# Cross attention in a pipeline of slots: the product with V for two pairs at once, and a new order of projection and residual

## The edit

The product with V (weigh) is done in the odd slots alone, for the pair of the slot before and of the slot itself, and the ring of probability tiles grows from 6 to 8. In slot 7 the output projection moves from ahead of the transposed scores to behind the product with V. On VectorE the residual of slot 0 moves behind the maxima of that slot. The bias matmul of the output projection gets 128 rows instead of 3 (the added ones are zero). V is held with 17 instead of 32 columns per head, and a product still reads 32 columns, the last 15 of them those of the next head. The sign of the shift is put on by ScalarE's copy and no longer by VectorE.

```diff
--- before.py
+++ after.py
@@ -46,8 +46,9 @@
 STACK = len(STACK_Q) * DK
 SHIFT = 2
 OUT = 2 * DK
+VCOL = DK + 1
 TILE = 512
-RING = 6
+RING = 8
 LATE = 4
 
 
@@ -145,6 +146,7 @@
             sp.dma_start(keep["sin"][:], dram["sin"]).then_inc(consts_in, 16)
             sp.dma_start(keep["band"][:], dram["band"]).then_inc(consts_in, 16)
 
+            sp.wait_ge(ones_set, 3)
             sp.wait_ge(part_step, 5)
             for k in range(3):
                 for t in range(T):
@@ -170,7 +172,8 @@
         @block.vector
         def _(dve):
             nc.vector.memset(one_row[:], 1.0).then_inc(ones_set, 1)
-            nc.vector.memset(keep["ones3"][:], 1.0).then_inc(ones_set, 1)
+            nc.vector.memset(keep["ones"][:], 1.0).then_inc(ones_set, 1)
+            nc.vector.memset(keep["bias"][:], 0.0).then_inc(ones_set, 1)
             for k, value in enumerate((EPS_LN, -0.5, -1.0)):
                 nc.vector.memset(keep["lnconst"][:, k * T:(k + 1) * T], value).then_inc(ones_set, 1)
             dve.wait_ge(ident_in, 16)
@@ -231,7 +234,7 @@
 
         @block.tensor
         def _(pe):
-            pe.wait_ge(ones_set, 6)
+            pe.wait_ge(ones_set, 7)
             for k, blks in enumerate(plan):
                 n = blks[0][0]
                 if k == len(attn) + 3:
@@ -328,7 +331,7 @@
         parts = {n: sb(f"{n}_parts", [P, 3, 2 * S], BF16) for n in "qk"}
         rest = by_sin
         q_stack, k_stack = bufs("q_stack", [P, H, S], BF16), bufs("k_stack", [P, H, S], BF16)
-        V = bufs("V", [P, T * H, OUT])
+        V = bufs("V", [P, T * H * VCOL + OUT - VCOL])
         smax = bufs("smax", [P, T, H])
         shift = sb("shift", [P, T, HALVES, SHIFT, H // 2], BF16)
         shiftT = bufs("shiftT", [SHIFT * H // 2, S], BF16, HALVES)
@@ -395,6 +398,10 @@
 
             for it in range(-1, B + LATE + 1):
                 steps(it // NBUF, it % NBUF)
+
+        def v_heads(buf):
+
+            return V[buf][:, 0:T * H * VCOL].rearrange("p (h d) -> p h d", d=VCOL)
 
         def pair_at(slot, first):
 
@@ -598,8 +605,8 @@
                 bb = b.before(1)
                 if bb.n >= 0:
                     act.wait_ge(shift_loaded[half][bb.buf], bb.rnd * 16 * SHIFT + 16 * SHIFT)
-                nc.scalar.activation(shiftT[half][:], shift_bank[half][0:SHIFT * 8, 0:S // 2].bitcast(BF16), ACT.Copy)\
-                    .then_inc(shiftT_copied, 1)
+                nc.scalar.activation(shiftT[half][:], shift_bank[half][0:SHIFT * 8, 0:S // 2].bitcast(BF16), ACT.Copy,
+                                     scale=-1.0).then_inc(shiftT_copied, 1)
 
             def copy_outT(b, half):
                 copy_out(b, weighted, PAIRS, PAIRS // 2 * (half + 1), out_bank[half][:],
@@ -625,10 +632,10 @@
                         high(b0, "q")
                     if slot == 5:
                         if b0.n == 0:
-                            act.wait_ge(consts_set, 2 * NBUF)
+                            act.wait_ge(consts_set, NBUF)
                         if b0.real:
                             copy_out(b0, projected["v"], 1, 1, bank_b[:].rearrange("p (h d) -> p h d", d=DK),
-                                     V[b0.buf][:, :, 0:DK], v_copied, [(weighted, b0.before(NBUF), PAIRS, PAIRS)])
+                                     v_heads(b0.buf)[:, :, 0:DK], v_copied, [(weighted, b0.before(NBUF), PAIRS, PAIRS)])
                         middle(b0, "q")
                     if slot == 6:
                         if b4.real:
@@ -654,12 +661,7 @@
         @block.vector
         def _(dve):
             for k in range(NBUF):
-                nc.vector.memset(V[k][:], 0.0).then_inc(consts_set, 1)
-            dve.wait_ge(consts_set, NBUF)
-            for k in range(NBUF):
-
-                nc.vector.memset(V[k][:, :, DK:DK + 1], 1.0).then_inc(consts_set, 1)
-            dve.wait_ge(consts_set, 2 * NBUF)
+                nc.vector.memset(V[k][:], 1.0).then_inc(consts_set, 1)
 
             def statistics(b, src, st, mom, taken, aggregated):
                 for t in range(T):
@@ -715,10 +717,10 @@
 
                 reached(dve, shift_transposed, b.before(1), HALVES, half + 1)
                 src = smax[b.buf][:, :, half * 8:half * 8 + 8]
-                nc.vector.tensor_scalar(shift[:, :, half, 0, :], src, -1.0, None, ALU.mult).then_inc(shift_high, 1)
+                nc.vector.tensor_copy(shift[:, :, half, 0, :], src).then_inc(shift_high, 1)
                 reached(dve, shift_high, b, HALVES, half + 1)
-                nc.vector.scalar_tensor_tensor(shift[:, :, half, 1, :], src, -1.0, shift[:, :, half, 0, :],
-                                               ALU.mult, ALU.subtract).then_inc(shift_ready, 1)
+                nc.vector.tensor_tensor(shift[:, :, half, 1, :], src, shift[:, :, half, 0, :], ALU.subtract)\
+                    .then_inc(shift_ready, 1)
 
             def divide(b, half):
 
@@ -753,8 +755,6 @@
             def steps(rnd, unit):
                 nxt, b0, b1, b2, b3, b4 = (Batch(rnd, unit, k) for k in range(-1, 5))
                 for slot in range(SLOTS):
-                    if slot == 0:
-                        residual(b4)
                     if slot == 1 and 0 <= b0.n < NBUF:
 
                         nc.vector.memset(k_stack[b0.n][STACK:P, :, :], 1.0).then_inc(ones_rows_set, 1)
@@ -773,6 +773,8 @@
                         shift_parts(b1, 0)
                     pair, late = pair_at(slot, S_FIRST)
                     maxima(Batch(rnd, unit, late), pair)
+                    if slot == 0:
+                        residual(b4)
                     if slot == 5:
                         divide(b3, 1)
                     if slot == 4 and nxt.real:
@@ -800,7 +802,7 @@
             def project_rows(bank, srcT, weight, biased):
 
                 if biased:
-                    nc.tensor.matmul(bank[:], keep["ones3"][:], keep["bias"][:], start=True, stop=True,
+                    nc.tensor.matmul(bank[:], keep["ones"][:], keep["bias"][:], start=True, stop=True,
                                      skip_group_check=True)
                 for t in range(T):
                     out = bank[:, t * D:(t + 1) * D]
@@ -872,8 +874,9 @@
                     h = 2 * pair + e
                     row = (h % 4) * OUT
                     for c in range(T):
+                        v_at = (c * H + h // 2 + PAIRS * (h % 2)) * VCOL
                         last = nc.tensor.matmul(out_bank[half][row:row + OUT, col + c * FAR:col + c * FAR + SPAN],
-                                                V[b.buf][:, c * H + h // 2 + PAIRS * (h % 2), :], ring_tile(probs, b, pair, c)[:, e, :],
+                                                V[b.buf][:, v_at:v_at + OUT], ring_tile(probs, b, pair, c)[:, e, :],
                                                 start=(c == 0), stop=(c == T - 1), skip_group_check=True)
                 last.then_inc(weighted, 1)
 
@@ -949,10 +952,18 @@
                     if slot == 2 and b0.real:
                         reached(pe, xT_copied, b0, 1, 1)
                         project_dims(bank_a, xT, keep["WqT"]).then_inc(projected["q"], 1)
+                    pair, late = pair_at(slot, ST_FIRST)
+                    scoresT(Batch(rnd, unit, late), pair)
                     if slot == 3:
                         if b3.real:
                             reached(pe, out_normed, b3, HALVES, 1)
                         shift_rows(b2, 1)
+                    if slot == 7:
+                        shift_rows(b1, 0)
+                    if slot % 2 == 1:
+                        for back in (1, 0):
+                            pair, late = pair_at(slot - back, PV_FIRST)
+                            weigh(Batch(rnd, unit, late), pair, b2)
                     if slot == 7:
                         if b3.real:
                             if b4.real:
@@ -961,12 +972,6 @@
                                 reached(pe, v_copied, b0, 1, 1)
                             reached(pe, attT_copied, b3, 1, 1)
                             project_rows(bank_b, attT, keep["WoT"], True).then_inc(att_projected, 1)
-                        shift_rows(b1, 0)
-
-                    pair, late = pair_at(slot, ST_FIRST)
-                    scoresT(Batch(rnd, unit, late), pair)
-                    pair, late = pair_at(slot, PV_FIRST)
-                    weigh(Batch(rnd, unit, late), pair, b2)
 
             run(steps)
 
@@ -1659,7 +1664,7 @@
                 return before_ffn.enter_context(nc.sbuf_tensor(name, shape, dt))
 
             keep["ident"], keep["identb"] = sba("ident", [P, P]), sba("identb", [P, P], BF16)
-            keep["ones3"], keep["bias"] = sba("ones3", [3, P], BF16), sba("bias", [3, T * D], BF16)
+            keep["ones"], keep["bias"] = sba("ones", [P, P], BF16), sba("bias", [P, T * D], BF16)
             keep["qk_bias"] = sba("qk_bias", [P, 4])
             keep["cos"], keep["sin"] = sba("cos", [P, S]), sba("sin", [P, 2 * S])
             keep["band"] = sba("band", [P, T, SPAN], BF16)
```

## The program it belongs to

```python
def _L0_xattn_ref(query, key, value, Wq, bq, Wk, bk, Wv, bv, Wo, bo):
    ...
    q = proj(query, Wq, bq)
    k = proj(key, Wk, bk)
    v = proj(value, Wv, bv)
    cos, sin = _rope_tables(S, D_K, q.dtype)
    q = q * cos + _rotate_half(q) * sin
    k = k * cos + _rotate_half(k) * sin
    scores = jnp.einsum('bhqd,bhkd->bhqk', q, k) / np.sqrt(D_K)
    dist = jnp.abs(idx[None, :] - idx[:, None])
    scores = jnp.where(dist <= WINDOW, scores, jnp.asarray(-1000000000.0, scores.dtype))
    p = jax.nn.softmax(scores, axis=-1)
    out = jnp.einsum('bhqk,bhkd->bhqd', p, v)
    out = out.transpose(0, 2, 1, 3).reshape(B, S, D_MODEL)
    return out @ Wo.T + bo
...
x = x + jnp.tanh(g_xattn[0]) * _L0_xattn_ref(_layernorm(x, axis=-1), ctx_1024, ctx_1024, ...)
x = x + jnp.tanh(g_ffn[0]) * _L0_ffn_ref(_layernorm(x, axis=-1), ...)
```

## Baseline

| | |
|---|---|
| median of 3 runs | 1431.67 us (1426.96 to 1432.68) |
| profiled execution, its time | 1429.06 us |
| its span in the profile | 1427.3 us |
| TensorE matmul (PE) busy | 1286.9 us (90%) |
| VectorE (DVE) busy | 1213.0 us (85%) |
| ScalarE (ACT) busy | 835.7 us (59%) |
| GpSimd (POOL) busy | 585.8 us (41%) |

### Its profile

One profiled execution on the slowest core, in us unless ns is written; L12 is line 12 of the kernel. 1 busy time (PEld: TensorE's weight loads), 2 busy tenths in 40 slices (PEclk: granted clock), 3 DMA queues, 4 the chain that ended last, 5 costly groups with the idle time before them and its releaser, 6 DMA issues. The chain is left out here.

```text
span 1427.3 us, 27869 instructions
## 1 busy us (share of the span) xinstructions
PE 1286.9 (90%) x8992; PEld 837.0 (59%) x8992; DVE 1213.0 (85%) x3572; ACT 835.7 (59%) x1336; POOL 585.8 (41%) x1392
## 2 busy tenths in 40 slices
PE   3378999999999999999999886999899979987998
PEld 2256777767777777777777552444343334436887
DVE  4678898989899898989898744999799989997886
ACT  2225565656565666666566544665577679993332
POOL 1127777777777777777777650000000000000000
PEclk9969999999999999999999997999999999997999
DMA  3175656565656566665656400222455546556674
GB/s 111 41 152 122 162 133 158 135 157 138 153 142 149 142 150 146 147 152 147 146 148 148 103 31 30 110 102 96 147 185 186 177 166 198 191 180 198 228 242 162
DMA packets 132369, 207.27 MB, mean 145 GB/s; under 512 B 11159, under 2 KB 97050, under 8 KB 126106
## 3 DMA queue, kind: packets, MB, share of 16 engines
q1 hardware_dynamic: 132250, 205.86, 51.6%
HBM read 125.60 MB, written 79.69 MB: 144 GB/s over the span
## 5 line engine op out<-in xcount | busy, mean ns | idle before, releaser
L705 DVE CUSTOM_DVE_ANT_0 psum<-psum,band 128x178 f32<-128x178 f32 x1024 | 318.2, 371 | 40.8 <-PE psum L833 40.5
L589 ACT ACTIVATE probs<-psum 128x356 f32<-128x356 f32 x512 | 209.8, 463 | 232.4 <-PE psum L850 232.2
L520 POOL TENSOR_SCALAR_AFFINE_SELECT probs<-probs 128x154 f32<-128x154 f32 (+1 forms) x512 | 213.7, 426 | 169.1 <-ACT probs L589 164.2
L1008 PE MATMUL psum<-xnT,w_upT 128*128 (+1 forms) x1152 | 261.7, 385 | 18.9 <-DVE maxima L1232 8.8
L1008 PEld LDWEIGHTS psum<-xnT,w_upT 128*128 128x128 f16 x1152 | 109.9, 99 | 170.5 <-issue 33.4
L875 PE MATMUL psum<-probs,V 128*32 128x178 f32 x2048 | 206.8, 321 | 2.0 <-POOL probs L529 1.9
L529 POOL TENSOR_SCALAR_AFFINE_SELECT probs<-probs 128x254 f32<-128x254 f32 (+1 forms) x512 | 189.1, 393 | 0.0
L833 PE MATMUL psum<-k_stack,q_stack 96*128 96x178 bf16 x1024 | 129.9, 244 | 20.2 <-issue 7.3
L1608 PE MATMUL psum<-w_downT,xnT 128*128 128x256 f16 x1152 | 128.5, 276 | 15.9 <-DVE xnT L1558 15.9
L705 DVE DVE_READ_ACCUMULATOR2_ANT smax<- 128x1 f32 x1024 | 141.4, 138 | 0.0
L1008 PE MATMUL psum<-xnT,w_gateT 128*128 (+1 forms) x576 | 127.3, 385 | 8.8 <-DVE xnT L1081 8.8
(11 more groups left out here) (190 smaller groups left out, 2296.2 us busy)
## 6 DMA issues: line engine op xcount, KB each, us to landing
k_parts_scratch<-k_parts SPq DMA_DIRECT2D x32, 384.0 KB, 2.6
q_parts_scratch<-q_parts SPq DMA_DIRECT2D x32, 384.0 KB, 2.6
k_stack<-k_parts_scratch SPq DMA_DIRECT2D x32, 384.0 KB, 5.1
q_stack<-q_parts_scratch SPq DMA_DIRECT2D x32, 384.0 KB, 5.0
gate_scratch<-g_stage SPq DMA_DIRECT2D x16, 768.0 KB, 3.3
g_in<-gate_scratch SPq DMA_DIRECT2D x16, 768.0 KB, 4.6
sig_scratch<-w_gateT SPq DMA_DIRECT2D x32, 384.0 KB, 2.4
sig_again<-sig_scratch SPq DMA_DIRECT2D x32, 384.0 KB, 3.4
```

Of the source, the lines that this page charges most:

```text
L520: nc.gpsimd.affine_select(out=t[:, :, 0:n], in_=t[:, :, 0:n], pattern=[[0, 2], [1, n]], compare_op=ALU.is_ge, fill=0.0, base=WINDOW - off, ...
L589: nc.scalar.activation(ring_tile(probs, b, pair, c)[:].rearrange("p e j -> p (e j)"), scoreT_bank[c][:, 0:2 * SPAN], ACT.Exp, scale=DK ** ...
L705: ins = nc.vector.tensor_tensor_reduce(out=mine, in0=mine, in1=keep["band"][:, t, :], scale=1.0, scalar=-3e38, op0=ALU.add, op1=ALU.max, a ...
L1008: last = nc.tensor.matmul(bank[:], weights[wp][:, c * I + f * P:c * I + (f + 1) * P], x_parts[:, c, bass.ds(j * (2 * TILE) + xp * TILE, TI ...
```

## Forecast, written ahead of the run

The prediction took TensorE and VectorE as both near their limit in attention, with VectorE hardly waiting. 0.3 to 0.5 us more a batch, 10 to 16 us over 32 batches, less perhaps 3 us, gave 1440 us (1413 to 1453).

## Timing with the edit

About level: a run takes 0.32% less time than it did.

| | before | after |
|---|---|---|
| median | 1430.74 us (20 runs) | 1424.8 us (20 runs) |
| ratio, with its 95% interval | | 0.9968 (0.9953 to 0.9982) |
| span of the profiled execution | 1427.3 us | 1421.0 us |
| TensorE matmul busy | 1286.9 us | 1210.4 us |
| VectorE busy | 1213.0 us | 1202.2 us |

The kernel is 0.3% faster by the ratio, 5.9 us by the medians; the forecast was 0.6% slower. The ratio is worked out from the single executions, so it is not quite that of the medians, and it leaves out two of the 20 of the changed kernel (2000.14 us at a mean granted clock of 0.559, and 1443.02 us at 0.91).

The account below looks back on a forecast made before the run.

Parts of the forecast that it names:

- the smallest of three chances: Chances given: 0.32 for faster by over 0.5%, 0.24 for within 0.5%, 0.44 for slower by over 0.5%.
- the chain from the shift parts to the scores: TensorE in slot 7: transposes, products with V, projection, transposes; scores of slot 0 at about 520.6, as late as before (520.51).
- perhaps 3 us back: Whole kernel: fewer and smaller fills of V at the start and slack elsewhere return perhaps 3 us.
- product with V about 1.2: TensorE, slot 7: the two products with V take about 1.2 us between shift transposes and projection.
- the 0.28 us gap: TensorE, after each product with V: next weight load 0.28 us late; four of eight gaps go, 1.1 us a batch.
- The residual: VectorE, slot 0: it used to lie in idle time, now follows it; 0.3 to 0.5 us more a batch.
- TensorE's gain: Attention stage: TensorE alone would need about 1.6 us less a batch, but the batch was not expected to get it.
- VectorE's few waits: VectorE hardly waits from the rope to the end of xmax, 2.1 us a batch in all.
- The rival: Shift subtraction before GpSimd's: chain 0.9 us earlier, batch about 23.0 us, kernel about 1418 us; no chance of its own.

## Review

### Why the prediction missed the direction

The forecast was 1440 us (1413 to 1453), slower; the kernel came out at 1424.8 us, 0.3% faster. The time lies in the range, the direction was wrong. A result within 0.5% of the kernel before had been given the smallest of three chances, 0.24. The lengths of a batch below are those that the clock did not stretch. The attention runs in steps of eight slots, a step to a batch.

**Main cause.** Two moves of the change, the projection behind the product with V and the residual behind the first maxima, take 0.60 us off each batch by themselves (23.53 to 22.93 us), and TensorE is busy 22.2 us of a batch instead of 22.9; with them and without the pairing the kernel took 1412.9 us against 1429.6. (The small edits, a ring of 8, 128 rows of bias, the layout of V and the sign of the shift, stayed in; they were not measured by themselves, and the traces show 0.07 us a batch for them, in the bias matmul.) The third part, the product for two pairs at once, gains as much when it stands alone: without the two moves the kernel took 1415.3 us. But on top of the moves it adds nothing: an undisturbed batch of the changed kernel takes 23.07 us, as there the chain from the shift parts to the scores, told below, sets the length. It only leaves TensorE idle (busy 175.77 instead of 193.69 us of 200), and with that idle time come stretches at half the clock, six of 3.4 us in the steady part, 1.59 us a batch each. With six idle-filling matmuls in slot 7 they vanish and the kernel takes 1416.2 us. So of a gain of about 12 us in the steady part some 9.5 us went back to the clock. (The kernel gained 5.9 us; the other 3 us lie behind the last batch's rope, and no run explains them. The prediction had perhaps 3 us back, in part from smaller fills of V at the start; at the start there is nothing of it, as the rope of the fifth batch comes at 147.9 us before and after.)

**The step that failed: the chain from the shift parts to the scores of slot 0.** TensorE can go on in slot 7 only when VectorE has the shift parts ready, and VectorE then waits for the scores. The prediction summed this chain as shift transposes 0.22, product with V about 1.2, projection 2.22 and transposes 0.49 us, so 4.1 us, and concluded that the scores of slot 0 would come as late as before. Measured it is 517.65 - 514.34 = 3.31 us, and counted from the rope of the batch the scores come after 18.66 us instead of 19.32. From there to the next rope it takes 4.42 us instead of 4.22. That is the batch's gain of 0.46 us, where 0.3 to 0.5 us of loss was forecast. The product for two pairs takes 0.76 us to the next start of other work, not 1.2, which is 0.44 us of the difference. The rest is in the other terms: the shift transposes take 0.11 us when the product follows them directly; bias and projection take 1.95 us, of which 0.07 us less is the bias matmul's and 0.20 us less comes where full-width transposes follow instead of those of the shift; the transposes take 0.44 us. With 0.82 us less in the chain the same sum gives about 23.2 us a batch, and 23.07 was measured. (The prediction put the batch before at 23.4 us; the two ropes it named, 501.2 and 524.73, are 23.53 us apart.)

**Why the product was mis-sized.** The prediction saw the 0.28 us gap between the end of the weight loads of one product and the next full-width load, and took the rest as work that adds up. But heads four in a row write to four groups of 32 output rows, each its own 32 columns of the array; one pair used two groups and left two idle. With both pairs put on the same two groups, and nothing else changed, it took 1.36 us from the product to the next work instead of 0.76, and the kernel took 1444.8 us. The Trainium skill, TensorEngine Tiling (Array Packing), Key Properties, says that different tiles can load and multiply in parallel and that a change of tiling mode drains the array. The trace agrees with both: 0.76 against 1.36 us for the same 16 records, and the gap of 0.28 us stays after each product, once for two pairs.

**The residual: right mechanism, wrong place.** The prediction said that behind the maxima it no longer fills VectorE's idle time, and costs 0.3 to 0.5 us. With the pairing and the projection early this is so: 22.15 us a batch with the residual ahead, 22.67 with it behind. With the projection last, as in the change, it is the reverse: the residual put back ahead waits 1.39 us for the projection, then VectorE waits 0.98 us for K, and a batch takes 23.62 instead of 23.07 us. It had to be weighed together with the move of the projection.

**The late projection.** With the pairing it costs (22.67 to 23.07 us a batch with the residual behind, 22.15 to 23.62 with it ahead): VectorE idles 1.91 us ahead of the maxima of slot 0. Without the pairing TensorE is the tighter engine, and there the new order of slot 7 is worth 4.26 instead of 5.02 us. Without the pairing no run had one of the two moves alone, so the share of each is not known.

**TensorE's gain.** 1.6 us less of TensorE's time a batch was forecast. It is more: TensorE is busy for 20.0 to 20.5 us of 23.07, against 22.9 of 23.53 before, so 2.4 to 2.9 us less. That little of it would reach the time was right for this change (0.46 us a batch), with VectorE's busy time within 1 us of 200 of what it was. But VectorE's few waits did not forbid more: with the pairing alone, without the two moves, an undisturbed batch took 22.15 us, 1.38 us less than before.

**The rival was not what happened.** The prediction's way to a faster kernel had the shift subtraction come out ahead of GpSimd's operation beside it, for a batch of about 23.0 us. The batch did come out near that, at 23.07 us, but in another way. The long form of 1.03 us is still there in slot 7, against 0.17 us in slot 3. The Trainium skill, SBUF — State Buffer, the section on the two separate sides, says that a VectorE instruction with two SBUF inputs and a GpSimd one that reads SBUF exclude each other for a whole instruction; the trace agrees, as the subtraction of 16 columns (347.10 to 348.13) ends with GpSimd's 1.16 us one (346.94 to 348.10).

**The clock was not in the prediction at all.** It took TensorE's gain to be time that the batch would hardly get, and did not ask whether idle time can cost. The granted clock of 0.50 behind slots 6 and 7, and the 1416.2 instead of 1424.8 us with part of that idle time filled, show that it can. So 1424.8 us lies nearer to the forecast than it would have without the drops: a loss that the prediction did not have made up for part of a chain that it had too long.

### What to carry to other kernels

Add a chain up anew from both sides when two moves are made at once; here the move of the residual changes its sign with that of the projection. Before work is taken off an engine that is not alone at the limit, ask what the engine will do with the free time: here it became waits, and the clock took back three quarters of what the shorter batches had gained. Small matmuls of 32 output columns are worth placing on four column groups in a row: the second pair took 0.02 us more that way, and 0.6 us more on the same two groups. Whether the kernel gains by it depends on what else is on the path, as the 1415.3 us without the moves and the 1424.8 us with them show.

### What the runs showed of the hardware that was not expected

- The clock fell though TensorE never stood still for more than 0.63 us in slots 6 and 7: a stretch with 2.59 of 3.70 us busy stood ahead of the drop. The next batch has the same waits and a like stretch (2.60 of 3.70 us), and no drop followed, as this row shows:

```profile
369.00:372.70 3.70, 2.60 (x21) 1.49 (x20) 3.60 (x19) 3.70 (x10) 3.54 (x10) 1.00 0.25 73
```

  The wait for a new batch's scores in slot 3 does not decide it either: it is 0.38 to 1.17 us in the six batches with a drop and up to 1.26 us in those without. So the runs show that the filled wait prevents the drop, not what decides in which batch it comes.
- TensorE's share of busy time alone does not tell it: the kernel with the moves alone, 193.69 of 200 us busy, has no drop in the steady part, the one with six extra matmuls in slot 7, 178.27 of 200 us, has none either, the changed one with 175.77 us has six, and the one with the pairing alone, busy 564.84 of 630 us and so no less than the one with the extra matmuls, has thirteen. Its longest waits, ahead of the scores of a new batch, are 2.4 us.
- The Trainium skill, TensorE: Matmul & The Clock Gate, A second HAM failure mode: psum-queue depth-cycling, tells of a kernel whose frequent short idles between groups of matmuls made the clock swing. The changed kernel's trace agrees in kind, with waits of 0.27, 0.27 and 0.63 us in slots 6 and 7 and, in six batches, the clock at 0.50 behind them.
- Two shift transposes followed by full-width matmuls took 0.22 us, followed by the 32-column product 0.11 us.
